# Two units' back transforms interleaved on four row groups, and evictions of 1024 columns, in a Fourier-layer kernel

## The chip, the cores and the metric

The kernel runs on the 8 cores of one Trainium2 chip, each with 8 of the 64 images, without communication. The metric is the device time of one execution in microseconds (us), that of the slowest core. The kernel before takes 286.99 us (median of 3 runs, 286.88 to 287.01).

## The reference

Four Fourier layers on 64x64 images with 32 channels, then a head to one channel, then two small transformer blocks (attention and a mixture of experts) on 64-wide tokens. What matters here is the loop over the layers:

```python
for i in range(L):                         # L = 4
    x1 = fourier_layer(h, fw[i])           # rfft2, 12 x 24 modes times weights, irfft2
    x1 = relu(conv1x1(x1, w1_w[i], w1_b[i]))
    x1 = conv1x1(x1, w2_w[i], w2_b[i])
    h = h + x1
h = relu(conv1x1(h, q1_w, q1_b))
h = conv1x1(h, q2_w, q2_b)
```

## The kernel before

The transforms are matmuls with DFT matrices. Values that need more than float16 are split in a high and a low part, so that one product is three (high by high, high by low, low by high). Each layer has a spectral stage (lift, transposes, mode mixing, mixing of channels) and then what is called here the **u stage**, which goes back to the image, applies the relu and goes forward again. The change is to the u stage.

The u stage works on 8 units (`OG`), each of 4 channels, two units to a pair:

- `t_product(l, p)`, one for a pair: 16 matmuls into the two banks of `T` (the inverse transform over x). ScalarE copies all 1024 columns as `t_h` (line 848), VectorE the rest as `t_l` (line 958).
- `u_product(l, n)`, one for a unit (line 579): 6 steps of 2 matmuls, 32 rows by 512 columns each (the inverse transform over y). The two of a step use different 32-row groups of the array and different PSUM banks: rows 0 to 63 for an even unit, rows 64 to 127 for an odd one. The steps 0 to 3 read `t_h`, 4 and 5 read `t_l` and wait for it. Even units go to the banks U0 and U1, odd ones to Q0 and Q1 (in the last layer to G0 and G1).
- ScalarE makes `r_h = relu(u)` in float16 (line 891) and VectorE `r_l`, what `r_h` left out (line 1023), each in two instructions of 512 columns, one for a bank.
- `g_product(l, n)` (line 603), in the layers 0 to 2: 24 matmuls of 48 columns, the forward transform over y of `r`; for each half of the unit it takes `r_h` twice and `r_l` once per block of columns. Its result goes by ScalarE to `g_full` (line 901), and GpSimd splits it into `gs_h` and `gs_l` (lines 351 and 353) for the units 0 to 5; ScalarE and VectorE do it for 6 and 7.
- `q_product(l, n)` (line 618): 12 matmuls of 64 rows, the head's share of this layer. For the layers 0 to 2 it is done in the next layer as filler where TensorE would wait (`fill`, 16 pieces); for layer 3 it is done in the u stage itself, in the place of `g_product`.

Every engine has its own queue, in the order of the program, and waits on semaphores. TensorE's order in the stage is written out by hand (line 702):

```python
for n in range(OG):
    u_product(l, n)
    if n % 2 == 0 and n // 2 + 1 < OG // 2:
        t_product(l, n // 2 + 1)
    if n >= 1 and l < L - 1:
        g_product(l, n - 1)
```

`u_product(l, n)` from n = 2 on waits until `r_l` of unit n - 2 is written, bank by bank, since it writes the banks that `r_l` reads. Unit 1 also waits for what used its banks before: in layer 0 for `grid_sb` (VectorE's copy of line 1010), in the layers 1 and 2 for `q_out` (ScalarE's two copies of line 883), in layer 3 for `wvo_sb` (line 1018). GpSimd's order over the layers is `q_split(0)`, `g_split(0)`, `q_split(1)`, `q_split(2)`, `g_split(1)`, `head_share(1)`, `q_split(3)`, `g_split(2)`, `head_share(2)`. `keep_warm` (line 459) issues matmuls of zeros that keep TensorE busy where it has nothing else.

## Time and profile before

| | |
|---|---|
| median of 3 runs | 286.99 us |
| the profiled execution | 287.88 us, 0.89 us over the median |
| its span, slowest core (core 6) | 285.9 us (1.98 us lie around it) |
| spans of the 8 cores | 278.2 to 285.9 us |
| TensorE busy | 271.3 us, 95% |
| VectorE, ScalarE, GpSimd busy | 166.3, 127.2 and 111.4 us |

One execution was profiled, and the page is that of its slowest core. All times in the trace are counted from the first instruction of that core. Lines are those of the kernel before. In names, `PE` is TensorE's matmul, `PEld` its weight load, `DVE` VectorE, `ACT` ScalarE, `POOL` GpSimd.

### The profile page before, as it was taken

The numbers are of one execution on the slowest core, as the hardware profiler recorded it, in microseconds if no ns is written. First come the engines' busy times: TensorE is split into PE (matmuls) and PEld (weight loads), VectorE is DVE, ScalarE is ACT, GpSimd is POOL, SyncE is SP. The second block draws the span as 40 slices with busy tenths as digits, with TensorE's granted clock in tenths as the row PEclk, the third lists the DMA queues.
The fourth block names the chain that finished last, engine by engine and source line by source line (L and its number), as shares of the span: only waits on it lengthen the run. The fifth ranks groups of instructions, "written<-read, shape, count | busy, mean of one in ns | idle before, by whom it ended". The sixth has DMA issues, their size and how long they took to land.

```text
span 285.9 us, 7252 instructions; the slowest of 8 cores (278.2 to 285.9 us)
## 1 busy us (share of the span) xinstructions
PE 271.3 (95%) x3115; PEld 183.3 (64%) x3115; DVE 166.3 (58%) x371; ACT 127.2 (44%) x241; POOL 111.4 (39%) x95
## 2 busy tenths in 40 slices
PE   8999899999999999999999989999999988999892
PEld 4779855668876565779846648797544345466452
DVE  5072658755446567372556673537375476787784
ACT  2042657742346568241648661445254441370240
POOL 5000069699400699300009999930000012173113
PEclk9999999999999999999999999999999989799999
DMA  6999700000180000000710000000000000000000
GB/s 142 318 289 357 224 1 2 3 2 2 37 284 14 2 2 2 2 0 2 236 59 1 3 2 3 2 2 0 2 0 2 0 0 2 0 3 0 0 2 18
DMA packets 3365, 14.50 MB, mean 51 GB/s; under 512 B 905, under 2 KB 1094, under 8 KB 3206
## 3 DMA queue, kind: packets, MB, share of 16 engines
q1 hardware_dynamic: 3248, 13.94, 15.5%
q8 instruction: 25, 0.41, 0.6%
q10 hardware_dynamic: 86, 0.09, 0.1%
q14 instruction: 6, 0.05, 0.1%
HBM read 13.91 MB, written 0.13 MB: 49 GB/s over the span
## 4 chain that ended last, share of the span: by engine, by line
PE 76%; DVE 13%; POOL 4%; ACT 3%; issue 2%; DMA 1%; DVEq 0%; ACTq 0%; POOLq 0%
PE bank_q L637 14%; DVE y_split L1005 6%; PE bank_u L599 6%; PE bank_q L459 5%; PE bank_g L541 5%; PE bank_q L599 4%; PE bank_u L541 4%; PE bank_t L576 4%; PE bank_g L615 3%; PE bank_g L512 3%; PE bank_t L541 3%; PE bank_t L650 2%; PE bank_g L599 2%; DVE r_l L1023 2%; PE bank_u L512 2%
## 5 line engine op out<-in xcount | busy, mean ns | idle before, releaser
L341 POOL TENSOR_TENSOR q_full<-pack_rest,q_w_spread 128x2048 f32<-128x2048 f32 x4 | 14.8, 3710 | 87.3 <-PE bank_q L637 53.9
L1023 DVE SCALAR_TENSOR_TENSOR r_l<-bank_u,r_h 128x512 f16<-128x512 f32 x32 | 20.6, 686 | 22.7 <-ACT r_h L891 22.6
L409 POOL TENSOR_TENSOR s_block_diagonal<-s_block_diagonal,minus_half 128x2 f32<-128x2 f32 x8 | 5.6, 696 | 58.3 <-DVE s_block_diagonal L1071 58.3
L459 PE MATMUL bank_q<-zeros 128*128 128x512 f16 x75 | 25.3, 472 | 0.9 <-DVE zeros L950 0.9
L637 PE MATMUL bank_q<-r_h,q_h 64*128 64x512 f16 x128 | 25.8, 380 | 0.0
L637 PE MATMUL bank_q<-r_l,q_h 64*128 64x512 f16 x128 | 25.5, 376 | 0.0
L637 PE MATMUL bank_q<-r_h,q_l 64*128 64x512 f16 x128 | 25.5, 376 | 0.0
L891 ACT ACTIVATE r_h<-bank_u 128x512 f16<-128x512 f32 x32 | 17.4, 595 | 15.7 <-PE bank_u L599 15.7
L958 DVE TENSOR_TENSOR t_l<-bank_t,t_h 128x1024 f16<-128x1024 f32 x16 | 19.6, 1225 | 7.4 <-ACT t_h L848 5.7
L615 PEld LDWEIGHTS bank_g<-pack_half,r_h 128*128 128x128 f16 x384 | 16.1, 96 | 6.8 <-issue 3.8
L576 PEld LDWEIGHTS bank_t<-pack_half,y_split 112*128 112x128 f16 x256 | 14.4, 98 | 8.8 <-issue 6.4
L615 PE MATMUL bank_g<-pack_half,r_l 128*128 128x48 f16 x192 | 17.7, 183 | 1.8 <-DVE r_l L1023 1.3
L576 PE MATMUL bank_t<-pack_half,y_split 112*128 112x128 f16 x256 | 17.9, 220 | 1.4 <-DVE y_split L1005 1.4
L615 PE MATMUL bank_g<-pack_half,r_h 128*128 128x48 f16 x384 | 18.9, 183 | 0.2
L848 ACT ACTIVATE t_h<-bank_t 128x1024 f16<-128x1024 f32 x16 | 16.4, 1026 | 5.6 <-PE bank_t L576 5.6
L353 POOL TENSOR_TENSOR gs_l<-mode_products,gs_h 128x384 f16<-128x384 f32 x18 | 18.0, 1000 | 1.4
L1023 DVE SCALAR_TENSOR_TENSOR r_l<-bank_q,r_h 128x512 f16<-128x512 f32 x24 | 15.4, 683 | 4.2 <-ACT r_h L891 4.2
L615 PEld LDWEIGHTS bank_g<-pack_half,r_l 128*128 128x128 f16 x192 | 15.0, 96 | 2.6 <-DVE r_l L1023 2.5
L599 PE MATMUL bank_u<-t_h,pack_half 32*128 32x512 f16 x128 | 16.6, 377 | 0.0
L346 POOL TENSOR_TENSOR q_l<-q_full,q_h 128x2048 f16<-128x2048 f32 x4 | 16.3, 4080 | 0.3
L863 ACT ACTIVATE s_block_diagonal<-bank_t 32x384 f32<-32x384 f32 x16 | 7.7, 481 | 18.8 <-PE bank_t L523 18.6
L541 PE MATMUL bank_g<-mode_weights,s_block_diagonal 128*64 128x64 f32 x256 | 15.9, 279 | 0.0
(268 smaller groups left out, 621.8 us busy)
## 6 DMA issues: line engine op xcount, KB each, us to landing
mode_weights<-in_w_modes SPq DMA_DIRECT2D x12, 768.0 KB, 7.9
mode_weights<-in_split SPq DMA_DIRECT2D x1, 2024.0 KB, 11.2
pack_rest<-in_rest SPq DMA_DIRECT2D x1, 831.5 KB, 13.9
head_acc<-in_x_head SPq DMA_DIRECT2D x4, 128.0 KB, 12.3
pack_half<-in_half SPq DMA_DIRECT2D x1, 312.0 KB, 13.8
pack_token<-in_token SPq DMA_DIRECT2D x1, 298.0 KB, 17.4
pack_fwd<-in_fwd SPq DMA_DIRECT2D x1, 160.0 KB, 2.9
pack_first<-in_first SPq DMA_DIRECT2D x1, 134.0 KB, 3.1
```

The costliest lines, as they stand in the source:

```text
L353: P.tensor_tensor(y_spectrum(t, 1, n), t.g_full[n % 2], y_spectrum(t, 0, n), ALU.subtract).then_inc(gp_low, 1)
L459: mm(bank[:], t.zeros[:].broadcast_to((128, 128)), t.zeros[:].broadcast_to((128, COLS)), start=True, stop=True)
L541: last = mm(o[:, :, j], t.s_bd[:, g, j, :, 2 * x3 + p], t.modes[l % 2][:, g, j, 2 * x3 + p], start=True, stop=True)
L576: last = mm(T[:, 128 * b:128 * b + 128], t.ys[0:112, b, 8 * p:8 * p + 8].rearrange("p a n -> p (a n)"), c["inv_x_h" if i == 0 else "inv_x_ ...
L599: last = mm(u_banks(l, n)[i][:], c["inv_y_" + b][own, 128 * k:128 * k + 128], t.t1[a][own, n // 2 % 2, k], start=(step == 0), stop=(step = ...
L615: last = mm(o, t.r[a][:, n, i, 128 * q:128 * q + 128], c["fwd_y_" + b], start=(a == 0 and b == "h"), stop=(a == 1))
L637: last = mm(QB[h][:], t.q[b][half, l % 2, 2 * n + i].rearrange("p m y -> p (m y)"), t.r[a][half, n, i], start=(first and i == 0 and step = ...
L848: A(t.t1[0][:, n % 2].rearrange("p k (b x) -> p k b x", x=S), T[:].rearrange("p (b k x) -> p k b x", k=2, x=S), cp).then_inc(t_high, 1)
L891: A(t.r[0][:, n, h], u_banks(l, n)[h][:], ACT.Relu).then_inc(r_high, 1)
L958: V.tensor_tensor(t.t1[1][:, n % 2].rearrange("p k (b x) -> p k b x", x=S), T[:].rearrange("p (b k x) -> p k b x", k=2, x=S), t.t1[0][:, n ...
L1005: V.tensor_tensor(t.ys[LO:LO + ROW, b, :, 0:KY], W1_BANKS[b // 2][64 * (b % 2):64 * (b % 2) + ROW, 0:C * KY].rearrange("p (a n) -> p a n", ...
L1023: V.scalar_tensor_tensor(t.r[1][:, n, h], u_banks(l, n)[h][:], 0.0, t.r[0][:, n, h], ALU.max, ALU.subtract).then_inc(r_low, 1)
```

## The change

1. `u_product` is replaced by two functions for a pair of units. `u_pair_first` issues steps 0 to 2 of the even unit, then in turn one step of the even unit (3, 4, 5) and one of the odd unit (0, 1, 2), so that four row groups and four banks are in use. `u_pair_second` issues steps 3 to 5 of the odd unit. `u_pair_first` stands where `u_product` of the even unit stood, `u_pair_second` where that of the odd unit stood.
2. The bank pairs U, G and Q become one tensor each, and `r_h` and `r_l` are made by one instruction of 1024 columns each.
3. `g_product` takes all 16 matmuls on `r_h` first and the 8 on `r_l` last.
4. `keep_warm` matmuls are added: 2 ahead of the last `g_product` of a layer and 2 inside it (into T0), and 3 after `head_weights` in layer 0.
5. GpSimd's order becomes `head_share(l)`, `g_split(l)`, `q_split(l + 1)` for l = 1, 2.

```diff
-WARM_START, WARM_FIRST, WARM_SECOND, WARM_FILL = 6, 1, 3, 1
+WARM_START, WARM_FIRST, WARM_SECOND, WARM_FILL, WARM_TAIL = 6, 1, 3, 1, 2
...
-                q_split(2)
-                g_split(1)
-                head_share(1)
-                q_split(3)
-                g_split(2)
-                head_share(2)
+                for l in range(1, L - 1):
+                    head_share(l)
+                    g_split(l)
+                    q_split(l + 1)
...
-                def u_product(l, n):
-
+                def u_ready(l, n):
 
                     pe.wait_ge(t_high, l * OG // 2 + n // 2 + 1)
...
+                    if n >= 2:
+
+                        pe.wait_ge(r_low, l * OG + n - 1)
+
+                def u_step(l, n, step):
+
+                    a, b, k = ((0, "h"), (0, "l"), (1, "h"))[step // 2] + (step % 2,)
+                    for i in range(2):
+                        own = slice(32 * (2 * (n % 2) + i), 32 * (2 * (n % 2) + i) + 32)
+                        last = mm(u_banks(l, n)[:, COLS * i:COLS * i + COLS], c["inv_y_" + b][own, 128 * k:128 * k + 128], t.t1[a][own, n // 2 % 2, k], start=(step == 0), stop=(step == 5))
+                    if step == 5:
+                        last.then_inc(u_ps, 1)
+
+                def u_pair_first(l, p):
+
+                    u_ready(l, 2 * p)
+                    for step in range(3):
+                        u_step(l, 2 * p, step)
+                    u_ready(l, 2 * p + 1)
+                    for step in range(3):
+                        if step == 1:
+                            pe.wait_ge(t_low, l * OG // 2 + p + 1)
+                        u_step(l, 2 * p, 3 + step)
+                        u_step(l, 2 * p + 1, step)
+
+                def u_pair_second(l, p):
+
+                    for step in range(3, 6):
+                        u_step(l, 2 * p + 1, step)
+
+                def g_product(l, n):
...
+                    pe.wait_ge(r_high, l * OG + n + 1)
+                    for a in range(2):
+                        if a == 1:
+                            if n == OG - 1:
+                                keep_warm(WARM_TAIL, T0)
+                            pe.wait_ge(r_low, l * OG + n + 1)
                         for i in range(2):
...
+                            for q in range(BQ):
+                                o = GB[n % 2][:, 96 * q:96 * q + 96].rearrange("p (m o) -> p m o", o=O4)[:, :, O2 * i:O2 * i + O2]
+                                for b in "hl" if a == 0 else "h":
...
                         head_weights()
+                        keep_warm(WARM_SECOND)
...
-                        u_product(l, n)
+                        if n % 2 == 0:
+                            u_pair_first(l, n // 2)
+                        else:
+                            u_pair_second(l, n // 2)
...
                     if l < L - 1:
+                        keep_warm(WARM_TAIL, T0)
                         g_product(l, OG - 1)
...
-                            for h in range(2):
-                                act.wait_ge(u_ps, 2 * (l * OG + n) + h + 1)
-                                if l > 0 and h == 0:
-
-                                    act.wait_ge(q_ps, (l - 1) * OG + n + 1)
-                                A(t.r[0][:, n, h], u_banks(l, n)[h][:], ACT.Relu).then_inc(r_high, 1)
+                            act.wait_ge(u_ps, l * OG + n + 1)
+                            if l > 0:
+
+                                act.wait_ge(q_ps, (l - 1) * OG + n + 1)
+                            A(t.r[0][:, n].rearrange("p i n -> p (i n)"), u_banks(l, n)[:], ACT.Relu).then_inc(r_high, 1)
...
-                            for h in range(2):
-                                dve.wait_ge(r_high, 2 * (l * OG + n) + h + 1)
-                                V.scalar_tensor_tensor(t.r[1][:, n, h], u_banks(l, n)[h][:], 0.0, t.r[0][:, n, h], ALU.max, ALU.subtract).then_inc(r_low, 1)
+                            dve.wait_ge(r_high, l * OG + n + 1)
```

TensorE's queue in layer 0 from unit 2 on, before (bank_u is the unit 2, bank_q the unit 3; a bracket is the wait of that instruction):

```order
L599 MATMUL bank_u<-t_h,pack_half 128x512 [waits r_low,t_high]
L599 MATMUL bank_u<-t_h,pack_half 128x512 [waits r_low]
L599 MATMUL bank_u<-t_h,pack_half 128x512 x6
L599 MATMUL bank_u<-t_l,pack_half 128x512 [waits t_low]
L599 MATMUL bank_u<-t_l,pack_half 128x512 x3
L576 MATMUL bank_t<-pack_half,y_split 128x128 [waits t_low]
L576 MATMUL bank_t<-pack_half,y_split 128x128 x15
```

and the same place after the change:

```order
L597 MATMUL bank_u<-t_h,pack_half 128x512 [waits r_low,t_high]
L597 MATMUL bank_u<-t_h,pack_half 128x512 x5
L597 MATMUL bank_u<-t_h,pack_half 128x512 [waits r_low,t_high]
L597 MATMUL bank_u<-t_h,pack_half 128x512
L597 MATMUL bank_q<-t_h,pack_half 128x512 x2
L597 MATMUL bank_u<-t_l,pack_half 128x512 [waits t_low]
L597 MATMUL bank_u<-t_l,pack_half 128x512
L597 MATMUL bank_q<-t_h,pack_half 128x512 x2
L597 MATMUL bank_u<-t_l,pack_half 128x512 x2
L597 MATMUL bank_q<-t_h,pack_half 128x512 x2
L574 MATMUL bank_t<-pack_half,y_split 128x128 [waits t_low]
L574 MATMUL bank_t<-pack_half,y_split 128x128 x15
```

The first six matmuls of unit 3 now stand ahead of the T product and of `g_product` of unit 1, and with them the wait for `r_l` of unit 1 (the second wait for r_low): the matmuls of unit 2 behind it wait too.

GpSimd's queue between the layers 0 and 1, as a difference (- before, + after):

```order
 L373 TENSOR_TENSOR head_acc<-head_acc,grid_part 128x512
-L341 TENSOR_TENSOR q_full<-pack_rest,q_w_spread 128x2048
-L344 CAST q_h<-q_full 128x2048
-L346 TENSOR_TENSOR q_l<-q_full,q_h 128x2048
+L359 TENSOR_TENSOR head_acc<-head_acc,d_spectrum 128x512 x2
 L351 CAST gs_h<-mode_products 128x96x4
```

The three instructions of `q_split(2)` leave the place ahead of `g_split(1)`, and the two of `head_share(1)` take it.

## Rows read from the trace of the kernel before

**Rows 1.** Stretches of core 6: length, busy PE, PEld, DVE, ACT, POOL (instructions), clock, DMA
```profile
61.40:95.20 33.80, 33.49 (x418) 25.82 (x416) 16.37 (x30) 13.42 (x26) 12.76 (x7) 1.00 0.21 71
95.20:116.00 20.80, 20.18 (x340) 12.27 (x340) 14.26 (x20) 15.15 (x29) 19.93 (x17) 1.00 0.01 2
116.00:149.80 33.80, 33.49 (x418) 25.83 (x416) 16.37 (x30) 13.41 (x26) 0.94 (x1) 1.00 0.18 63
```

**Rows 2.** The chain that ended last, layers 0 and 1: start, length, what
```profile
40.70 1.40 PE bank_u L599 x12
...
61.36 1.40 PE bank_q L637 x12
...
95.22 1.40 PE bank_u L599 x12
...
99.72 1.40 PE bank_u L599 x12
101.12 1.00 PE bank_t L576 x16
...
102.72 1.40 PE bank_q L599 x12
104.12 0.71 PE bank_g L615 x24
104.83 1.40 PE bank_u L599 x12
...
115.96 1.40 PE bank_q L637 x12
```

**Rows 3.** The same chain, layers 2 and 3
```profile
146.47 3.36 PE bank_q L637 x30
...
170.84 1.40 PE bank_q L637 x12
...
204.95 1.40 PE bank_u L599 x12
...
212.55 1.40 PE bank_q L637 x12
```

**Rows 4.** Timeline of TensorE, layer 1: start, length, runs of like instructions
```profile
99.66 1.04 PE L599 MATMUL bank_u<-t_h,pack_half 32*128 32x512 f16 x8
100.53 0.59 PE L599 MATMUL bank_u<-t_l,pack_half 32*128 32x512 f16 x4
```

**Rows 5.** Timeline of ScalarE, layers 1 and 2 (in brackets: idle before, what ended it)
```profile
97.65 1.02 ACT L848 ACTIVATE t_h<-bank_t 128x1024 f16<-128x1024 f32 x1
...
101.16 1.08 ACT L891 ACTIVATE r_h<-bank_u 128x512 f16<-128x512 f32 x2 [0.64 <-PE bank_u L599]
...
106.81 0.49 ACT L901 ACTIVATE mode_products<-bank_g 128x384 f32<-128x384 f32 x1 [1.57 <-POOL gs_l L353]
...
149.86 1.08 ACT L883 ACTIVATE d_spectrum<-bank_q 128x512 f32<-128x512 f32 x2 [2.32 <-PE bank_q L637]
```

**Rows 6.** Timeline of VectorE, layers 0, 1 and 3
```profile
41.15 0.28 DVE L1010 COPY grid_part<-bank_q 128x128 f32<-128x128 f32 x1
...
98.71 1.22 DVE L958 TENSOR_TENSOR t_l<-bank_t,t_h 128x1024 f16<-128x1024 f32 x1
99.85 1.28 DVE L1023 SCALAR_TENSOR_TENSOR r_l<-bank_q,r_h 128x512 f16<-128x512 f32 x2
...
114.19 1.29 DVE L1023 SCALAR_TENSOR_TENSOR r_l<-bank_q,r_h 128x512 f16<-128x512 f32 x2 [0.90 <-ACT r_h L891]
...
203.89 0.16 DVE L1018 TENSOR_TENSOR wvo_l<-bank_g,wvo_h 64x64 f16<-64x64 f32 x1
...
230.33 1.41 DVE L1037 TENSOR_TENSOR head_acc<-head_acc,bank_q 128x256 f32<-128x256 f32 x4 [0.82 <-PE bank_q L637]
```

**Rows 7.** Timeline of TensorE, layer 0 after `head_weights`, and the end of layer 1's u stage
```profile
32.20 0.49 PE L559 MATMUL bank_t<-pack_rest,y_spectrum 128*128 128x128 f32 x2 [0.89 <-DVE y_spectrum L995]
...
115.54 0.20 PE L615 MATMUL bank_g<-pack_half,r_l 128*128 128x48 f16 x1
```

More of the change, by code:

```diff
@@ L458, in keep_warm @@
                     for _ in range(count):
-                        mm(bank[:], t.zeros[:].broadcast_to((128, 128)), t.zeros[:].broadcast_to((128, COLS)), start=True, stop=True)
+                        mm(bank, t.zeros[:].broadcast_to((128, 128)), t.zeros[:].broadcast_to((128, COLS)), start=True, stop=True)
                 pe.wait_ge(warm, 1)
@@ L590, in u_product @@
                         pe.wait_ge(wvo_sb, 2)
-                    for step, (a, b, k) in enumerate((a, b, k) for a, b in ((0, "h"), (0, "l"), (1, "h")) for k in range(2)):
-                        if step == 4:
-                            pe.wait_ge(t_low, l * OG // 2 + n // 2 + 1)
-                        for i in range(2):
-                            if step == 0 and n >= 2:
-                                pe.wait_ge(r_low, 2 * (l * OG + n - 2) + i + 1)
-                            own = slice(32 * (2 * (n % 2) + i), 32 * (2 * (n % 2) + i) + 32)
-                            last = mm(u_banks(l, n)[i][:], c["inv_y_" + b][own, 128 * k:128 * k + 128], t.t1[a][own, n // 2 % 2, k], start=(step == 0), stop=(step == 5))
-                            if step == 5:
-                                last.then_inc(u_ps, 1)
+                    if n >= 2:
[20 more added lines that the diff above has]
+                        u_step(l, 2 * p + 1, step)
                 def g_product(l, n):
@@ L607, in g_product @@
                         pe.wait_ge(g_full, l * GP + n - 1)
[L608 to L615 removed]
+                    pe.wait_ge(r_high, l * OG + n + 1)
[4 more added lines that the diff above has]
+                            pe.wait_ge(r_low, l * OG + n + 1)
+                        for i in range(2):
+                            for q in range(BQ):
+                                o = GB[n % 2][:, 96 * q:96 * q + 96].rearrange("p (m o) -> p m o", o=O4)[:, :, O2 * i:O2 * i + O2]
+                                for b in "hl" if a == 0 else "h":
+                                    last = mm(o, t.r[a][:, n, i, 128 * q:128 * q + 128], c["fwd_y_" + b], start=(a == 0 and b == "h" and i == 0 and q == 0), stop=(a == 1 and i == 1 and q == BQ - 1))
                     last.then_inc(g_ps, 1)
```

36 lines of the change are left out of this document (15 added, 21 removed).

## The prediction

> **What bounds the kernel now.** I read the shares of busy time first: TensorE is busy 95% of the span, the next engine 58%. The table of stretches says the same of a u stage by itself: in 20.80 us of layer 1 TensorE is busy 20.18, GpSimd 19.93, ScalarE 15.15, VectorE 14.26, all at a granted clock of 1.00, which is the 2.4 GHz level [rows 1]. GpSimd's share needs the next view, the chain of waits, and there the u stage of layer 1 is a row of TensorE's own pieces, one behind the other: a pair of units takes from 99.72 to 104.83, 5.11 us, made of 1.40 for the even unit, 1.60 for the T product and the `g_product` between, 1.40 for the odd unit and 0.71 for its `g_product` [rows 2]. GpSimd is busy but late for nobody that matters: ScalarE once waited 1.57 us for it [rows 5], and the chain of layer 1 went on over TensorE. So the u stages are bound by TensorE, and they last 61.36 - 40.70 = 20.66 us in layer 0, 115.96 - 95.22 = 20.74 in layer 1 [rows 2], 170.84 - 149.83 (the end of the piece at 146.47) = 21.01 in layer 2, and 25.38 in layer 3, from 204.95 [rows 3] to VectorE's first sum at 230.33 [rows 6].
>
> **What it saves on TensorE.** Four steps of a unit take 100.53 - 99.66 = 0.87 us [rows 4], 0.217 a step, and each step is two matmuls on two row groups side by side. Six steps are 1.30; the 0.10 that is left of the 1.40 I take for the change from 32-row tiles to whole ones. The change puts three steps of the odd unit beside three of the even unit. If four groups run side by side as two do, a pair has 9 rounds and not 12, which saves 3 x 0.217 = 0.65 us, 16 times: 10.4 us. Four groups at once appear nowhere in the trace. The bounds are 0.217 for such a round (as for two) and 0.433 (two by two); below 0.217 nothing, since each matmul streams its 512 columns. I take 0.217, for the row it is nearest to: two groups with a bank each don't disturb one another.
>
> **What it adds: a wait in a new place.** The first step of the odd unit writes the banks from which VectorE reads the odd unit before it. Before, that step stood behind the T product and a `g_product`, and never waited. Now it stands ahead of both, and it is written in turn with the last steps of the even unit, so the wait for `r_l` holds all that follows in TensorE's queue. I call Y the time at which these shared rounds begin, and follow one turn from Y to the next in the layers 0 to 2:
> - three shared rounds and the change of tiles, 1.40 - 3 x 0.217 = 0.75;
> - T product and `g_product` of the odd unit before, 102.72 - 101.12 = 1.60 [rows 2];
> - `u_pair_second`: six steps were visible to ScalarE 101.16 - 99.66 = 1.50 after the first began [rows 4, 5], so three are after 1.50 - 0.65 = 0.85;
> - `r_h` in one piece of 1024 columns: `t_h` has this size and takes 1.02, and VectorE starts on it at 98.71, 0.04 after its end [rows 5, 6]: 1.06;
> - `r_l` in one piece: `t_l` has this size and takes 1.22 [rows 6]; from the end of `r_l` at 114.19 + 1.29 = 115.48 to TensorE's matmul at 115.54 [rows 6, 7] it is 0.06: 1.28.
>
> The sum is **5.54 us**. TensorE's own work in that turn is 0.75 + 1.60 + (0.65 + 0.10) + 0.71 + 0.65 = 4.46, so it stands idle 1.08 us in each turn, and the turn takes 0.43 more than the 5.11 of before. A second chain is nearly as long: `r_h` of the even unit is there at Y + 1.91, and VectorE then takes `r_l`, `t_l` and `r_l`, which follow one another by 99.85 - 98.71 = 1.14 [rows 6]: 1.91 + 1.14 + 1.14 + 1.28 = 5.47. It holds in the first turn, which has no `g_product` before `u_pair_second`.
>
> **Start and end of a stage.** The first shared rounds now also wait for what used the odd banks. In the layers 1 and 2 that is ScalarE's copy of the head's sums, which ends at 149.86 + 1.08 = 150.94 [rows 5], with 0.06 more 1.17 after the stage's start: Y0 = 1.17, and 0.52 of it is new idle time. In layer 0 it is VectorE's copy, at 41.15 + 0.28 = 41.43: Y0 = 0.79. In layer 3 it was done at 204.05 [rows 6], ahead of the stage: Y0 = 0.65. From the last Y to the end, in the layers 0 to 2: 0.75, `g_product` 0.71, 0.85, 1.06, 1.28, and the 8 matmuls on `r_l` with a change of tiles, 0.30 (before, 11 matmuls and this change took 115.96 - 115.54 = 0.42): 4.95. In layer 3 each turn has `q_product`, 1.40 [rows 3], and the T product with its changes, 1.00 [rows 2]: 0.75 + 1.00 + 1.40 + 0.85 + 1.06 + 1.28 = 6.34, where before it was 4 x 1.40 + 1.00 = 6.60. Its end is 0.75 + 1.40 + 0.85 + 1.06 + 1.28, then three rounds more (0.65) and 0.44 until VectorE has the sum: 6.43.
>
> **The other parts.** `r_h` and `r_l` as one piece each save little (1.02 for 1.08, 1.22 for 1.29), and TensorE is not waiting for their sum; what they cost is that `r_l` no longer starts on one half while ScalarE does the other, and that is in the turn above. `r_h` before `r_l` in `g_product` is the same 24 matmuls; I count it at nothing except at the end, where 16 of them lie under VectorE's `r_l`. The 4 added matmuls of zeros at the end, 4 x 0.22 = 0.87, lie in the wait of 0.85 + 1.06 + 1.28 less 0.75, 0.71 and 0.40 for the 16, some 1.3 us: nothing. If that wait were gone they would cost 0.87 a layer. The 3 after `head_weights`, 0.65, lie in a wait of 0.89 for VectorE [rows 7]: nothing. GpSimd's new order takes `q_split` off the head of the stage of the layers 1 and 2 and puts it behind. ScalarE's wait of 1.57 us [rows 5] goes; what it held up on TensorE was at most 21.01 - 20.66 = 0.35 us in layer 2, and this is in the sum, since I count from the measured 21.01. Behind the stage it meets the spectral stage, and there it costs nothing: the stretch of 33.80 us with 12.76 us of GpSimd in it is as long, and VectorE as busy in it (16.37 us), as that with 0.94 [rows 1]. No DMA is moved.
>
> **The sum.** A stage is Y0, a turn of 5.47, two of 5.54 and the end. Layer 0: 0.79 + 5.47 + 11.08 + 4.95 = 22.29, against 20.66: +1.63. Layer 1: 22.67 against 20.74: +1.93. Layer 2: 22.67 against 21.01: +1.66. Layer 3: 0.65 + 5.47 + 2 x 6.34 + 6.43 = 25.23 against 25.38: -0.15. Together +5.07 us. The profiled execution would go from 287.88 to 292.95; the median lies 0.89 below it, so I predict 286.99 + 5.07 = **292.1 us**. The saved 10.4 us are real work gone, and more comes back as waiting.
>
> **The rivals.**
> - *Four groups do not run at the pace of two.* For it: no row shows four, and each writes a bank of its own. Against: two side by side cost nothing. Each 0.1 us on a shared round comes back 48 times, since every one lies on the turn: halfway to two by two it is 292.1 + 48 x 0.108 = 297.3, and two by two, so that the change doesn't do what it says, 302.5. The Trainium skill's page "TensorE: Matmul & The Clock Gate", section "Part 3: Packing small matmuls", gives 3.07 as the measured gain of four row tiles with 512 columns; by that figure a shared round would be an estimated 4 x 0.217 / 3.07 = 0.283 us, and the time 48 x 0.066 = 3.2 us above mine, 295.3. No row here shows four tiles at once.
> - *Faster: the wait for `r_l` is not reached in time to matter.* From the first step of `u_pair_second` to the visible `r_l` I count 3.19 us, and TensorE has 0.75 + 0.71 + 0.65 = 2.11 us of work meanwhile. If it were 2.11 or less, the stages would stay bound by TensorE: 10.4 saved, less the new waits at the starts (0.52 twice and 0.14) and the longer ends (1.02 + 0.04 + 1.22 + 0.06 where `r_h` and `r_l` in halves took 0.63 + 1.29 + 0.06, so 0.36 in each layer) leaves 7.8 us: 279.2 us. At 2.76 a turn is as long as before; that is the point from which it decides. Against it: the three terms come from rows of the same sizes on the same engines, and they are short by 0.43 us.
> - *No change: the sums cancel.* The excess is 1.6 to 1.9 us a layer. Were the handovers shorter than the 0.04 to 0.10 that I took at each of six places and the starts hidden, a layer would lose 0.4 us and layer 3 gain more: 287 us.
>
> **How the numbers follow.** A measurement of this kernel can tell about 0.2% from no change, 0.6 us. The forecast has a chance of 0.74, four groups at a slower pace 0.13, the faster case 0.08, the sums that cancel 0.05. The first two are slower: 0.87. Faster 0.08, same 0.05. The range holds the forecast with 2.5 us below it, for handovers that are shorter and a turn of 5.3, and on the other side the first rival up to halfway, 297.0.
>
> **What would show it.** In the trace after: the first shared matmul of a turn preceded by idle TensorE of about 1.1 us that ended with `r_l` (0.4 in layer 3); turns of 5.5 us, and 6.3 in layer 3; TensorE busy some 10 us less; an idle time of 0.5 us for ScalarE's copies at the start of the layers 1 and 2; ScalarE no longer waiting for GpSimd. Shared rounds longer than 0.22 us would show the first rival. The prediction is wrong if the pairs follow one another at 4.5 us, or if the chain of waits leads through GpSimd in the u stages.

## The result and the profile after

The changed kernel takes **296.77 us** (median; 295.85 to 299.86) where the kernel before took 286.94 beside it. The two medians are 9.8 us apart. The ratio of all runs of the two is 1.039, with an interval of 1.034 to 1.044, which is 11.2 us (9.7 to 12.7). So it is slower, by about twice the 5.1 us that were predicted. The profiled execution took 295.85 us with a span of 294.1 on the slowest core, core 5.

The page of the profile after: the first line, the shares of busy time, TensorE's busy tenths and its granted clock in 40 slices, the shares of the chain by line, and three groups of section 5.

```profile
span 294.1 us, 7218 instructions; the slowest of 8 cores (290.3 to 294.1 us)
## 1 busy us (share of the span) xinstructions
PE 268.0 (91%) x3130; PEld 179.3 (61%) x3130; DVE 163.7 (56%) x339; ACT 126.3 (43%) x209; POOL 111.6 (38%) x95
...
PE   8999988899998898999997889999989988899893
...
PEclk9799989999999757999999999999999977999997
...
PE 66%; DVE 20%; ACT 8%; issue 2%; DMA 1%; POOL 1%; DVEq 0%
...
L1044 DVE SCALAR_TENSOR_TENSOR r_l<-bank_u,r_h 128x1024 f16<-128x1024 f32 x16 | 19.6, 1225 | 40.5 <-ACT r_h L913 40.5
L913 ACT ACTIVATE r_h<-bank_u 128x1024 f16<-128x1024 f32 x16 | 16.4, 1024 | 35.3 <-PE bank_u L597 35.3
L597 PE MATMUL bank_u<-t_h,pack_half 32*128 32x512 f16 x128 | 20.5, 398 | 10.6 <-DVE r_l L1044 9.4
```

VectorE has 20% of the chain that ended last and TensorE 66%, where they had 13% and 76% before. The single pieces of 1024 columns last what was taken for them, 1.02 us on ScalarE and 1.22 on VectorE. Two things are new. The matmuls of the back transform (L597) now have 10.6 us of idle TensorE ahead of them, and 9.4 of that ended with `r_l`: this is the predicted wait. And the row PEclk has a "7 5 7" in the middle, in its slices 14 to 16 (of 7.35 us each, so from 95.6 to 117.6), which is in the u stage of layer 1: stretches in which the clock that TensorE was granted is half of what it was before, called **falls** from here on. That was not predicted, and it also makes the busy time of TensorE look good: 268.0 us busy, only 3 us less than before, since the same matmuls are busy for longer at half clock and 15 matmuls of zeros were added.

**A stage at full clock.** TensorE, then ScalarE and VectorE, in the u stage of layer 2 on core 5, which runs from the first row to `q_product` at 178.14 (start, length, what; in brackets the idle time ahead and what ended it).

```profile
154.98 0.82 PE L597 MATMUL bank_u<-t_h,pack_half 32*128 32x512 f16 x6
156.32 0.39 PE L597 MATMUL bank_u<-t_h,pack_half 32*128 32x512 f16 x2 [0.52 <-ACT d_spectrum L906]
156.33 0.39 PE L597 MATMUL bank_q<-t_h,pack_half 32*128 32x512 f16 x2
156.54 0.39 PE L597 MATMUL bank_u<-t_l,pack_half 32*128 32x512 f16 x2
156.56 0.38 PE L597 MATMUL bank_q<-t_h,pack_half 32*128 32x512 f16 x2
156.75 0.39 PE L597 MATMUL bank_u<-t_l,pack_half 32*128 32x512 f16 x2
156.77 0.38 PE L597 MATMUL bank_q<-t_h,pack_half 32*128 32x512 f16 x2
157.08 1.07 PE L574 MATMUL bank_t<-pack_half,y_split 112*128 112x128 f16 x16
...
161.87 0.39 PE L597 MATMUL bank_u<-t_h,pack_half 32*128 32x512 f16 x2 [1.23 <-DVE r_l L1044]
...
165.69 0.82 PE L597 MATMUL bank_u<-t_h,pack_half 32*128 32x512 f16 x6
167.52 0.39 PE L597 MATMUL bank_u<-t_h,pack_half 32*128 32x512 f16 x2 [1.01 <-DVE r_l L1044]
...
173.17 0.39 PE L597 MATMUL bank_u<-t_h,pack_half 32*128 32x512 f16 x2 [1.01 <-DVE r_l L1044]
...
176.37 0.37 PE L633 MATMUL bank_g<-pack_half,r_l 128*128 128x48 f16 x8 [0.41 <-DVE r_l L1044]
...
178.14 0.39 PE L655 MATMUL bank_q<-r_h,q_h 64*128 64x512 f16 x2
```

```profile
155.09 1.09 ACT L906 ACTIVATE d_spectrum<-bank_q 128x512 f32<-128x512 f32 x2 [2.32 <-PE bank_q L655]
...
165.10 1.02 ACT L913 ACTIVATE r_h<-bank_q 128x1024 f16<-128x1024 f32 x1
```

```profile
163.79 1.23 DVE L1044 SCALAR_TENSOR_TENSOR r_l<-bank_u,r_h 128x1024 f16<-128x1024 f32 x1 [2.06 <-ACT r_h L913]
164.93 1.21 DVE L980 TENSOR_TENSOR t_l<-bank_t,t_h 128x1024 f16<-128x1024 f32 x1
166.15 1.22 DVE L1044 SCALAR_TENSOR_TENSOR r_l<-bank_q,r_h 128x1024 f16<-128x1024 f32 x1
...
175.09 1.23 DVE L1044 SCALAR_TENSOR_TENSOR r_l<-bank_u,r_h 128x1024 f16<-128x1024 f32 x1 [2.06 <-ACT r_h L913]
```

How to read them: the shared rounds begin at 156.32, 161.87, 167.52 and 173.17, so the turns are 5.55, 5.65 and 5.65 us. In a shared round four matmuls start within 0.02 us (156.32 and 156.33, and two of each), and the next round follows after 0.215 us (156.32, 156.54, 156.75). That is the 0.217 of two groups alone [rows 4]: **four row groups run at the pace of two**. The idle time ahead of a turn is 1.01 us, and it ends 0.15 us after VectorE's `r_l` (166.15 + 1.22 = 167.37, then 167.52).

This stage lasts 178.14 - 154.98 = 23.16 us. At full clock the stages have the same length on every core that shows one: 22.77 in layer 0, 23.16 in the layers 1 and 2, 25.56 in layer 3, together 94.65. Before, all eight cores had 20.66, 20.74, 21.01 and 25.45 by the same count, together 87.86. So at full clock the stages are **6.8 us** longer, where 5.1 were predicted: this is the new waiting less the work that the shared rounds save.

**A stage at half clock.** Core 5 again, the u stage of layer 1: stretches of it, with length, busy time of PE, PEld, DVE, ACT, POOL, granted clock and DMA, then four rows of TensorE inside the second stretch.

```profile
93.30:99.60 6.30, 5.04 (x72) 2.52 (x70) 3.04 (x3) 4.41 (x6) 3.12 (x4) 1.00 0.01 3
99.60:113.30 13.70, 13.11 (x144) 7.98 (x146) 5.97 (x6) 6.46 (x8) 4.03 (x6) 0.50 0.00 1
113.30:121.10 7.80, 6.38 (x128) 3.66 (x124) 4.61 (x5) 4.33 (x6) 5.38 (x7) 1.00 0.01 2
```

```profile
100.19 0.61 PE L597 MATMUL bank_u<-t_h,pack_half 32*128 32x512 f16 x2 [1.23 <-DVE r_l L1044]
...
100.57 0.66 PE L597 MATMUL bank_u<-t_l,pack_half 32*128 32x512 f16 x2
...
101.00 0.66 PE L597 MATMUL bank_u<-t_l,pack_half 32*128 32x512 f16 x2
...
101.59 1.89 PE L574 MATMUL bank_t<-pack_half,y_split 112*128 112x128 f16 x16
```

From 99.6 to 113.3 the granted clock is 0.50, the level of 1.2 GHz. A round takes 0.43 us there (100.57 to 101.00), the T product 1.68 (from 101.59 to the next piece at 103.27), and the first turn 8.1 us. TensorE has hardly any idle time in it (13.11 us busy of 13.70), because it is slower than the `r_l` that it would wait for, and the clock comes back while it is busy. This stage takes 27.81 us, 4.65 more than at full clock. The other falls in u stages are of 3.4 us each, and each costs about 1.5 (24.25 for 22.77 in layer 0, 26.20 for 23.16 with two of them). Every core has such a fall in one to three of its u stages; the kernel before has none in a u stage, on any core: its stage in [rows 1] has 1.00, with TensorE busy 20.18 us of 20.80. In the stage at full clock here, it is busy 18.87 of 23.16:

```profile
154.98:178.14 23.16, 18.87 (x342) 11.13 (x341) 13.45 (x12) 14.88 (x20) 12.43 (x15) 1.00 0.01 2
```

The profiled execution doesn't give the 9.8 us as one sum. The u stage of layer 0 begins at 33.7 to 40.6 us before and at 34.7 to 37.4 after, by core, and the slowest core of before is one of the late ones (40.6). On core 5 the four stages take 13.0 us more, and it began 5.6 us earlier. `fill_wait` below separates the clock from the waits better.

### The profile page after: what moved, and what is told of

It reads as the page before. It is cut to its first block, busy times and chain, and to the rows that moved or that the text cites. A ratio compares the mean times of both kernels' runs of the same rounds, so it can differ in the third digit from the quotient of the medians.

```text
span 294.1 us, 7218 instructions; the slowest of 8 cores (290.3 to 294.1 us)
## 1 busy us (share of the span) xinstructions
PE 268.0 (91%) x3130; PEld 179.3 (61%) x3130; DVE 163.7 (56%) x339; ACT 126.3 (43%) x209; POOL 111.6 (38%) x95
## 4 chain that ended last, share of the span: by engine, by line
PE 66%; DVE 20%; ACT 8%; issue 2%; DMA 1%; POOL 1%; DVEq 0%
PE bank_q L655 12%; DVE r_l L1044 9%; PE bank_u L597 6%; ACT r_h L913 5%; PE bank_g L539 5%; DVE y_split L1027 5%; PE bank_q L457 4%; PE bank_u L539 4%; PE bank_t L574 3%; PE bank_t L539 2%; PE bank_g L510 2%; DVE t_l L980 2%; PE bank_g L633 2%; PE bank_t L668 2%; ACT y_split L897 2%
## 5 line engine op out<-in xcount | busy, mean ns | idle before, releaser
L1044 DVE SCALAR_TENSOR_TENSOR r_l<-bank_u,r_h 128x1024 f16<-128x1024 f32 x16 | 19.6, 1225 | 40.5 <-ACT r_h L913 40.5
L913 ACT ACTIVATE r_h<-bank_u 128x1024 f16<-128x1024 f32 x16 | 16.4, 1024 | 35.3 <-PE bank_u L597 35.3
L597 PE MATMUL bank_u<-t_h,pack_half 32*128 32x512 f16 x128 | 20.5, 398 | 10.6 <-DVE r_l L1044 9.4
L359 POOL TENSOR_TENSOR head_acc<-head_acc,d_spectrum 128x512 f32<-128x512 f32 x4 | 5.0, 1265 | 47.2 <-ACT d_spectrum L906 47.2
L574 PE MATMUL bank_t<-pack_half,y_split 112*128 112x128 f16 x256 | 20.4, 237 | 1.4 <-DVE y_split L1027 1.4
L351 POOL CAST gs_h<-mode_products 128x384 f16<-128x384 f32 x18 | 9.0, 502 | 30.3 <-ACT mode_products L923 30.3
L871 ACT ACTIVATE t_h<-bank_t 128x1024 f16<-128x1024 f32 x16 | 16.4, 1024 | 8.0 <-PE bank_t L574 8.0
L597 PEld LDWEIGHTS bank_u<-t_h,pack_half 32*128 32x128 f16 x128 | 5.4, 93 | 23.5 <-issue 21.2
L633 PEld LDWEIGHTS bank_g<-pack_half,r_h 128*128 128x128 f16 x384 | 12.7, 100 | 7.6 <-issue 5.5
L597 PE MATMUL bank_q<-t_h,pack_half 32*128 32x512 f16 x96 | 16.8, 434 | 0.0
L1044 DVE SCALAR_TENSOR_TENSOR r_l<-bank_q,r_h 128x1024 f16<-128x1024 f32 x12 | 14.7, 1222 | 3.0 <-ACT r_h L913 3.0
```

What stands on the lines that cost most here:

```text
L574: last = mm(T[:, 128 * b:128 * b + 128], t.ys[0:112, b, 8 * p:8 * p + 8].rearrange("p a n -> p (a n)"), c["inv_x_h" if i == 0 else "inv_x_ ...
L597: last = mm(u_banks(l, n)[:, COLS * i:COLS * i + COLS], c["inv_y_" + b][own, 128 * k:128 * k + 128], t.t1[a][own, n // 2 % 2, k], start=(s ...
L633: last = mm(o, t.r[a][:, n, i, 128 * q:128 * q + 128], c["fwd_y_" + b], start=(a == 0 and b == "h" and i == 0 and q == 0), stop=(a == 1 an ...
L871: A(t.t1[0][:, n % 2].rearrange("p k (b x) -> p k b x", x=S), T[:].rearrange("p (b k x) -> p k b x", k=2, x=S), cp).then_inc(t_high, 1)
L913: A(t.r[0][:, n].rearrange("p i n -> p (i n)"), u_banks(l, n)[:], ACT.Relu).then_inc(r_high, 1)
L1044: V.scalar_tensor_tensor(t.r[1][:, n].rearrange("p i n -> p (i n)"), u_banks(l, n)[:], 0.0, t.r[0][:, n].rearrange("p i n -> p (i n)"), AL ...
```

## The experiments

Where nothing else is said, each is the changed kernel with the edit shown. The kernel before ran again beside each group of experiments, with medians of 285.74 to 287.06, so two kernels of different groups are better compared by their ratios than by their medians. "Stages" are the layers 0 to 3 at full clock, each from its first back-transform matmul to the first `q_product` behind the last `g_product`, in layer 3 to 0.44 us after the last matmuls of `q_product`.

| kernel | median us | ratio to before, interval | stages at full clock | falls in u stages |
|---|---|---|---|---|
| the changed kernel | 296.77 | 1.039 (1.034 to 1.044) | 22.77, 23.16, 23.16, 25.56 | all cores |
| no_interleave | 285.97 | 0.999 (0.995 to 1.004) | 20.98, 20.97, 20.97, 26.28 | none |
| halves | 291.68 | 1.020 (1.013 to 1.026) | 22.09, –, 22.47, 24.05 | all cores |
| fill_wait | 294.16 | 1.026 (1.021 to 1.031) | 22.77, 22.62, 22.62, 25.67 | none |
| old_pool | 297.08 | 1.036 (1.030 to 1.041) | –, 23.16, 23.16, 25.56 | all cores |
| interleave_only | 292.75 | 1.022 (1.015 to 1.028) | 22.06, 22.45, 22.45, 24.05 | all cores |
| no_fillers | 297.90 | 1.039 (1.033 to 1.046) | 22.77, 23.16, 23.16, 25.56 | all cores |
| t_ahead | 293.58 | 1.025 (1.020 to 1.031) | 20.46, 20.46, 20.46, 25.13 | all cores |
| t_ahead_halves | 288.03 | 1.006 (1.003 to 1.009) | –, 19.37, 19.37, 23.65 | all cores |
| t_ahead_warm | 282.17 | 0.988 (0.982 to 0.994) | 19.37, 19.37, 19.37, 23.49 | none |
| t_ahead_no_shared | 287.47 | 1.004 (0.999 to 1.008) | 20.11, 20.11, 20.12, 25.45 | none |
| t_ahead_adjacent | 283.65 | 0.992 (0.988 to 0.996) | 19.73, 19.74, 19.74, 23.67 | none |

A dash is where no core was without a fall. In the kernels named t_ahead... one T product (1.00 us) stands ahead of the first back transform, outside the stage as counted: in all five in the layers 0 to 2, in layer 3 in the first two alone. There 1.00 has to be added before a stage is compared with before.

**no_interleave: everything but the shared rounds.**

```diff
-                        if n % 2 == 0:
-                            u_pair_first(l, n // 2)
-                        else:
-                            u_pair_second(l, n // 2)
+                        u_ready(l, n)
+                        for step in range(6):
+                            if step == 4:
+                                pe.wait_ge(t_low, l * OG // 2 + n // 2 + 1)
+                            u_step(l, n, step)
```

> The change with the six steps of each unit in the order of before (no shared rounds); all other parts as changed. Theory (the wait for r_l ahead of the shared rounds sets the turn, and the idle time it makes lets the clock fall): TensorE bounds the stages again at 5.1 us a pair, no stretch at half clock in the u stages, the stage ends 0.3 us later than before for the evictions in one piece: 287.9 us, 287.2 to 289.0. Rival (the evictions of 1024 columns or GpSimd's order cost the time): 292 us or more.

The loss goes with this edit: 285.97 us, ratio 0.999, whose interval holds 1. That is even below the range expected. No core has a fall of the clock in a u stage. Of the 6.8 us, 5.5 go with the shared rounds. The stages still sum to 1.3 us more than before (0.3 and 0.2 in the layers 0 and 1, nothing in layer 2, 0.8 in layer 3), which belongs to the other parts of the change; the time of the whole kernel doesn't show that much (the interval ends at 1.004, 1.2 us). So most of the longer stages, and all falls in them, come with the shared rounds and what they wait for.

**halves: `r_h` and `r_l` in two pieces of 512 again.** The semaphore counts are doubled to match.

```diff
-                            act.wait_ge(u_ps, l * OG + n + 1)
-                            if l > 0:
+                            for h in range(2):
+                                act.wait_ge(u_ps, 2 * (l * OG + n) + h + 1)
+                                if l > 0 and h == 0:
...
-                            A(t.r[0][:, n].rearrange("p i n -> p (i n)"), u_banks(l, n)[:], ACT.Relu).then_inc(r_high, 1)
+                                A(t.r[0][:, n, h], u_banks(l, n)[:, COLS * h:COLS * h + COLS], ACT.Relu).then_inc(r_high, 1)
...
-                            dve.wait_ge(r_high, l * OG + n + 1)
+                            for h in range(2):
+                                dve.wait_ge(r_high, 2 * (l * OG + n) + h + 1)
```

> The change with r_h and r_l in two instructions of 512 columns each. Theory: r_l of the odd unit is there 0.36 us earlier, so a turn at full clock takes 5.3 us and not 5.65, and a stage of the layers 0 to 2 some 21.7 us and not 23.2; with full clock 288 us, with one or two stretches of half clock in the slowest core 290 to 293 us. Rival (the turn is set by TensorE or by VectorE's throughput): turns of 5.6 and 296 us.

VectorE on core 3, one turn:

```profile
45.25 1.29 DVE L1046 SCALAR_TENSOR_TENSOR r_l<-bank_u,r_h 128x512 f16<-128x512 f32 x2 [1.62 <-ACT r_h L914]
46.70 1.23 DVE L981 TENSOR_TENSOR t_l<-bank_t,t_h 128x1024 f16<-128x1024 f32 x1 [0.16 <-ACT t_h L871]
47.84 1.28 DVE L1046 SCALAR_TENSOR_TENSOR r_l<-bank_q,r_h 128x512 f16<-128x512 f32 x2
```

The total, 291.68, is in the range expected, but the turn is 5.49 us (shared rounds at 43.78, 49.27, 54.76) and not the 5.3 expected. The idle time ahead of it falls from 1.01 to 0.85. The rows say why: `r_l`, `t_l` and `r_l` follow one another with 0.16 us between at most, and the last begins when VectorE is through with `t_l`. The second chain of the prediction, that of VectorE, has taken over. Splitting the evictions gets back 0.7 us in a stage of the layers 0 to 2 and 1.5 in layer 3.

**fill_wait: matmuls of zeros in the wait.** They write the even unit's bank just before its first step, and change no result.

```diff
                     u_ready(l, 2 * p)
+                    if p > 0:
+                        keep_warm(4 if l < L - 1 else 1, U0)
+                    elif 0 < l < L - 1:
+                        keep_warm(2, U0)
                     for step in range(3):
```

> The change with matmuls of zeros into the even unit's banks ahead of its step 0: four in each turn of the layers 0 to 2, one in layer 3, two at the start of the layers 1 and 2, some 0.2 us less than the measured waits. Theory (idle TensorE lets the clock fall, and the waits themselves stay): turns of 5.65 us as in the change, granted clock 1.00 in all u stages on all cores, 293.7 us, 293 to 294.5, and spans that differ less from core to core. Rival (the clock falls for another reason, as the four groups at once): 296 to 299 us and half clock as before. Rival (the waits are no waits of TensorE's queue): each filler adds its own time, 300 us.

TensorE on core 5 around one turn of layer 2, and the stretch of the stage:

```profile
165.50 0.36 PE L637 MATMUL bank_g<-pack_half,r_l 128*128 128x48 f16 x8
165.70 1.03 PE L457 MATMUL bank_u<-zeros 128*128 128x512 f16 x4
166.66 1.35 PE L597 MATMUL bank_u<-t_h,pack_half 32*128 32x512 f16 x8
167.63 0.39 PE L597 MATMUL bank_q<-t_h,pack_half 32*128 32x512 f16 x2
```

```profile
149.97:172.59 22.62, 21.47 (x353) 11.86 (x353) 13.46 (x12) 14.45 (x20) 12.43 (x15) 1.00 0.01 2
```

With zeros the turn is still 5.65 us (the first `bank_q` matmuls at 161.98 and 167.63), since the way over `r_h` and `r_l` sets it. But TensorE is busy 21.47 us of 22.62, and the granted clock is 1.00 in all u stages of all eight cores. Four row groups still run at once here, so it isn't they that let the clock fall. The kernel is faster than the changed one, by 2.6 us by the medians (294.16 for 296.77) and by 3.7 by the ratios (1.026 for 1.039). Its loss against before, 7.1 us (7.5 by the ratio), is about what the stages give: 93.68 and 2 x 0.54 for the zeros ahead of the stages of the layers 1 and 2, less 87.86, is 6.9. So the loss is **some 7 us of waiting (what is left of it after the work saved) and some 3 to 4 us of half clock**.

**old_pool: GpSimd's old order.**

```diff
-                for l in range(1, L - 1):
-                    head_share(l)
-                    g_split(l)
-                    q_split(l + 1)
+                q_split(2)
+                g_split(1)
+                head_share(1)
+                q_split(3)
+                g_split(2)
+                head_share(2)
```

> The change with GpSimd's order of before (q_split ahead of g_split in the layers 1 and 2). Theory (GpSimd's order is worth little): ScalarE waits once in each of the layers 1 and 2 for gs_l, up to 1 us late in the stage; within 1 us of the change, 296 to 298 us. Rival (the new order hides a larger cost): 299 us or more; rival (the new order itself costs time behind the stage): 295 us or less.

297.08 us and the same stages at full clock: no effect of the order shows here.

**interleave_only: the kernel before with the shared rounds alone.** Evictions, forward transform, GpSimd and fillers are those of before.

```diff
-                        u_product(l, n)
+                        if n % 2 == 0:
+                            u_pair_first(l, n // 2)
+                        else:
+                            u_pair_second(l, n // 2)
```

> The kernel before with the shared rounds alone: evictions of 512 columns, g_product's order, GpSimd's order and fillers as before. Theory (the shared rounds with their wait are the loss, and the other parts matter only through the length of the wait): turns of 5.3 us and stretches of half clock in the u stages, as in the version of the change with evictions in halves (291.7 us): 290.5 to 294. Rival (the other parts together cost something of their own): 289 or less.

292.75 us, ratio 1.022: the shared rounds by themselves bring 2.2 of the 3.9%, and the clock falls too (stages of 23.7 for 22.45). The rest comes only when the evictions in one piece are put to them: `no_interleave` has these pieces without shared rounds and loses nothing. The stages are those of `halves`, so the order inside `g_product`, GpSimd's order and the fillers at the stage's end, which are in `halves` and not here, are worth nothing together.

**no_fillers: without the added `keep_warm`.**

```diff
-WARM_START, WARM_FIRST, WARM_SECOND, WARM_FILL, WARM_TAIL = 6, 1, 3, 1, 2
+WARM_START, WARM_FIRST, WARM_SECOND, WARM_FILL, WARM_TAIL = 6, 1, 3, 1, 0
...
-                        keep_warm(WARM_SECOND)
```

> The change without the added matmuls of zeros at the stage's end and after head_weights. Theory (they lie in waits): the same length of each stage at full clock, 22.8 and 23.2 us; 295.5 to 299 us, as the change. Rival (the fillers delay the last g_product): stages 0.4 us or more shorter, 295 or less. Rival (they hold the clock up): more stretches of half clock, 299 or more.

297.90 us, ratio 1.039, as with them. The stages at full clock are the same to 0.01 us, so the added matmuls cost nothing there, as predicted. For the clock they only move the places where it falls: without them it falls on seven cores at the end of a stage (at 61.0, 119.3 and 176.6 us, for instance), and with them it doesn't fall there, but in more of the stages (15 of 32 with a fall, 9 without the fillers). Most of the idle time is at the turns, and the fillers stand at the ends.

**t_ahead: the T product one pair further ahead.** If the wait for `r_l` is the fault, work that doesn't need `r_l` should stand between. Here the T product of pair 1 is issued before the stage, and that of pair p + 2 after `g_product` of the even unit of pair p. ScalarE's and VectorE's parts of it move in the same way.

```diff
                     fill(5)
+                    t_product(l, 1)
                     for n in range(OG):
...
-                        if n % 2 == 0 and n // 2 + 1 < OG // 2:
-                            t_product(l, n // 2 + 1)
...
+                        if n % 2 == 1 and n // 2 + 2 < OG // 2:
+                            t_product(l, n // 2 + 2)
```

> The change with the T product moved one pair ahead: that of pair 1 before the stage's first unit, that of pair p + 2 behind g_product of unit 2p, with t_h and t_l at the matching places of ScalarE's and VectorE's queues. It takes 1.0 us of TensorE's work out of the loop from the shared rounds to u_pair_second and puts it in the wait. Theory: a turn is 0.75 + 0.71 + 0.85 + 1.06 + 1.28 + 0.15 = 4.8 us in the layers 0 to 2 with 0.25 idle, and bound by TensorE at 5.95 us in layer 3; stages of 20.8 us and 23.2 us; granted clock 1.00; 285 us, 283.5 to 286.5. Rival (the turn is bound by something else, ScalarE or VectorE): turns over 5.3 us, 289 us or more.

This missed: 293.58 us. The stage is even shorter than expected, 20.46 (20.8 expected), but the T product of 1.00 now stands ahead of it; I had compared the two stages as if they held the same work. From the first back transform of layer 1 to that of layer 2 it is 97.69 to 153.01 = 55.32 us on core 0, against 54.60 on core 6 before. By stages, with the 1.00 added, it is 2.7 us more than before. The rest is the clock: core 7 takes 24.41 for 20.46 in layer 0 and 26.69 for 25.13 in layer 3, 5.5 us. TensorE is busy 17.34 us of 20.46 in a stage at full clock, 85%, hardly more than the 81% of the changed kernel. The waits are now mostly ahead of `g_product`, for `r_h` and `r_l` of the unit just done.

**t_ahead_halves: the same with pieces of 512**, the edits of `halves` and of `t_ahead` together.

> As t_ahead, with r_h and r_l in two instructions of 512 columns. Theory: the loop is 4.4 us and TensorE's own work 4.55 us a turn, so the shared rounds give what they save; stages of 19.4 us in the layers 0 to 2 and 22.9 in layer 3, clock 1.00: 280.5 us, 279.5 to 282.5, faster than the kernel before and than the change. Rival (another wait takes over, as t_h or g_copied): 284 us or more.

Core 0, three stretches around the u stage of layer 0:

```profile
38.89:43.40 4.51, 2.94 (x62) 1.93 (x61) 3.35 (x5) 3.55 (x6) 4.43 (x2) 1.00 0.02 4
43.40:53.60 10.20, 10.20 (x112) 5.58 (x111) 4.64 (x7) 5.21 (x9) 5.45 (x7) 0.50 0.01 2
```

A miss by 7.5 us in the time, though as expected in the stages of the layers 1 and 2: 19.37 on all eight cores, where 19.4 was expected. The error is of the same two kinds as in `t_ahead`: the T product outside the stage (4 x 1.00), and the clock. The rows show its fall: after 4.51 us in which TensorE was busy for 2.94, the clock is 0.50 for 10.2 us, and the stage takes 23.5 us. In layer 0 all cores have a fall, in layer 3 seven of eight, near the places where the waits now are.

**t_ahead_warm: zeros at those places.** In layer 3 the T product of pair 1 goes behind the first shared rounds, where a wait of 2.2 us was.

```diff
                     fill(5)
-                    t_product(l, 1)
+                    if l == 0:
+                        keep_warm(2)
+                    if l < L - 1:
+                        t_product(l, 1)
                     for n in range(OG):
...
+                        if n == 0 and l == L - 1:
+                            t_product(l, 1)
+                        if n == 1 and l < L - 1:
+                            keep_warm(4 if l == 0 else 3, G1)
                         if n >= 1 and l < L - 1:
                             g_product(l, n - 1)
```

> t_ahead_halves with matmuls of zeros where TensorE stood idle at the head of a stage (two more ahead of the second T product of layer 0, four ahead of g_product of unit 0 in layer 0 and three in the layers 1 and 2), and in layer 3 with the T product of pair 1 behind the first shared rounds, where it fills 1.0 of the 2.2 us in which TensorE waited for r_l of unit 0. Theory (what t_ahead_halves lost to its forecast is half clock that followed idle TensorE in the layers 0 and 3): granted clock 1.00 in all u stages, stages of 19.4 us in the layers 0 to 2 and 23.3 in layer 3; 281 us, 280 to 282.5, faster than the kernel before by 1.5 to 2.3%. Rival (the clock falls in layer 0 for another reason): 286 us or more.

```profile
span 279.5 us, 7306 instructions; the slowest of 8 cores (276.5 to 279.5 us)
...
PE 262.7 (94%) x3142; PEld 178.1 (64%) x3142; DVE 165.6 (59%) x371; ACT 128.8 (46%) x241; POOL 111.9 (40%) x95
```

**282.17 us, ratio 0.988 (0.982 to 0.994): faster than both kernels.** The time is in the range expected, the gain of 1.2% a little under the 1.5 to 2.3% that went with it. All u stages have the same length on all cores, 19.37 and 23.49, with a granted clock of 1.00. In layer 0 only zeros were added, and they end the falls; in layer 3 there are none, and there it is the T product in the wait that does. The stages agree with the gain: 19.37 + 1.00 less 20.66, 20.74 and 21.01, and 23.49 less 25.45, is -3.3 us in all; the ratio makes it -3.5, the two medians -4.7. TensorE's busy time is 8.6 us less than before, 262.7 for 271.3.

**t_ahead_no_shared: the same without the shared rounds**, with the edit of `no_interleave`.

> t_ahead_warm with the six steps of each unit in the order of before (no shared rounds written). Theory (the shared rounds are what shortens the stages once nothing waits for r_l): TensorE bounds the stages at 5.1 us a pair, 20.5 to 21 us a stage and 26 in layer 3; 286 us, 284.5 to 287.5. Rival (the T product ahead is the gain by itself): within 1 us of t_ahead_warm.

287.47 us, no different from before. So it is the shared rounds that bring the gain, 5.3 us by the medians (287.47 to 282.17), 4.5 by the ratios and 4.2 by the stages, once nothing waits ahead of them, and not the T product's new place.

**t_ahead_adjacent: the twelve steps of a pair without any taking of turns.** All six of the even unit, then all six of the odd one.

```diff
+                        if n % 2 == 0:
+                            for m in (n, n + 1):
+                                u_ready(l, m)
+                                for step in range(6):
+                                    if step == 4:
+                                        pe.wait_ge(t_low, l * OG // 2 + m // 2 + 1)
+                                    u_step(l, m, step)
```

> t_ahead_warm with both units of a pair one behind the other, six steps and six steps, nothing interleaved in the program, at the place of the even unit. In the trace of t_ahead_halves matmuls of the odd unit start beside the even unit's first three steps, ahead of their place in the program. Theory (each row group takes its next matmul as soon as it is free, whatever the order written among the groups): the 24 matmuls of a pair take 6 or 7 rounds of 0.217 us where r_l is there, and the time is within 2 us of t_ahead_warm, 280 to 284. Rival (the order written is what lets four groups run at once): 12 rounds a pair, 286 us or more.

TensorE on core 0, layer 1:

```profile
101.01 0.82 PE L597 MATMUL bank_u<-t_h,pack_half 32*128 32x512 f16 x6
101.46 0.39 PE L597 MATMUL bank_q<-t_h,pack_half 32*128 32x512 f16 x2
101.67 0.38 PE L597 MATMUL bank_u<-t_h,pack_half 32*128 32x512 f16 x2
101.69 0.38 PE L597 MATMUL bank_q<-t_h,pack_half 32*128 32x512 f16 x2
```

283.65 us, 1.5 more than with the order written by hand, and still faster than before. Although all twelve `bank_u` matmuls are written ahead of the first `bank_q`, the first two `bank_q` matmuls start at 101.46, beside the third step of the even unit, and from there on four groups run together. The whole pair takes 1.85 us (101.01 to the `g_product` at 102.86), where twelve steps one behind the other would be 12 x 0.217 = 2.6. The odd unit's row groups don't wait for the even unit's.

## Why the prediction was right in sign and short in size

- *The new wait.* Right. The idle time ahead of a turn, ended by `r_l`, was put at 1.08 us and is 1.01; in layer 3 it was put at 0.4 and is 0.32, in two of the three turns.
- *The turn* was put at 5.54 and is 5.65. The term that was too small is the handover at its end: I took 0.06 us from `r_l` to the matmul [rows 6, 7], and it is 0.15. The 0.06 was that of a matmul of `g_product`, and there it is still so (175.09 + 1.23 = 176.32, then 176.37 in the stage above); ahead of a back transform it is 0.15, in `halves` too (47.84 + 1.28 = 49.12, then 49.27). Why the two differ isn't settled. In layer 3 it is 6.45 for 6.34, by the same term. The first turn, 5.47, is 5.55.
- *The start* was put at 1.17 in the layers 1 and 2 and is 1.34: half of the difference is the same handover, half that ScalarE's copies end later in the stage (ScalarE is done at 155.09 + 1.09 = 156.18, and the first matmul comes at 156.32). The end was put at 4.95 and is 4.97.
- *These small terms together.* A stage of the layers 0 to 2 is 0.5 us longer than predicted, that of layer 3 0.3: 6.8 us where 5.1 was forecast. This is the smaller part of the miss. An error of 0.1 us in a handover counts here some fifteen times.
- *The granted clock* has no term in the sum. **This is the step that failed:** the clock was put at nothing without a reason, and it cost some 3 to 4 us. I read 1.00 in [rows 1] and priced each instruction at that rate, although I had worked out that TensorE would stand idle for a fifth of each turn, and all rows with a granted clock of 1.00 were of stages in which it hardly stood idle. `fill_wait` shows that it is the idle time that does it: zeros in the waits, the turn unchanged, no fall in a u stage on any core, 2.6 us less (3.7 by the ratios). The Trainium skill's page "TensorE: Matmul & The Clock Gate" says under "A second HAM failure mode: psum-queue depth-cycling" that short idle times between groups of matmuls, as they come with going round the PSUM banks, can make the clock go back and forth. The trace agrees with that: 1.01 to 1.23 us of waiting for a bank in each turn, and stretches of 0.50.
- *Four groups at the pace of two.* Right, 0.215 us a round; the first rival falls. The figure of 3.07 for four row tiles that the Trainium skill's page "TensorE: Matmul & The Clock Gate" gives under "Part 3: Packing small matmuls", which would have given 0.283, is not borne out here: four matmuls in the time of one are a gain of four.
- *The faster rival* (the wait isn't reached) was refuted for this kernel, but it is what happens in `t_ahead_warm`: there the turn is 4.84 us (98.13 to 102.97), under the 5.11 of before. But some 3.5 us came of the 7.8 that this rival gave, and one reason is that `g_product` then waits for `r_l` of the unit right ahead of it (0.21 us at 101.77 on core 0, in this turn).
- *GpSimd's order, the order inside `g_product`, the added fillers* were priced at nothing or next to it. `old_pool`, `interleave_only` and `no_fillers` agree. GpSimd no longer delays ScalarE, as predicted, and no gain from it shows.
- *The pieces of 1024 columns* were said to cost in the turn and at the end. `halves` shows 5.1 us between the two kernels (296.77 to 291.68). The stages at full clock give 3.6 of it: 0.7 in each of three, 1.5 in layer 3. The rest isn't resolved; falls are in 22 of the 32 stages of `halves` and in 15 of the changed kernel's, but none of them is as long as the 13.7 us.
- *What was taken to show it* was there, but for one: TensorE's busy time fell by 3.3 us and not by 10. The matmuls at half clock are longer, and the forecast of 10 also left out that the 15 added matmuls of zeros are busy time, 15 x 0.22 = 3.3 us.

What stays open: why the first fall comes in one layer on one core and in another on the next, and why it lasted 13.7 us on core 5 and 3.4 on most. The experiments show that idle time brings it and that zeros prevent it, not how much idle time can be borne: `t_ahead_warm` bears some (18.18 us busy of 19.37 in layer 1) without a fall.

## What to carry to other kernels

Staggering independent chains over row groups paid here only when the wait that it moves forward was covered. Follow the buffer that the pulled-forward step writes, add up the round trip over the engines that empty it, shorten it (here evictions in halves), put work in between that doesn't need it (here the next T product), and fill what is left. With the first two of these the kernel was still 0.6% slower than before, with all three it is 1.2% faster; the last two without the first were not tried. And when a change leaves TensorE idle for part of each turn, give the granted clock a term of its own in the sum (a fall of 3.4 us cost 1.5 here), or fill the wait with matmuls of zeros.

## What the hardware showed that was not expected

- **The clock falls although no single wait is long.** With three waits of 1.0 to 1.2 us and one or two of 0.4 to 0.5 in a stage, the granted clock goes to 0.50 for 3.4 us at a time, once for 13.7, in 15 of the 24 stages of the layers 0 to 2; the other nine have the same waits and keep 1.00 (in the layers 1 and 2 23.16 us, TensorE busy for 18.87). With zeros in the waits, busy 21.47 of 22.62, all 24 keep it.
- **Matmuls on other row groups start ahead of matmuls written before them.** In `t_ahead_warm` the first eight matmuls of the even unit are written ahead of the odd unit's, and on core 0 the odd unit's first pair starts beside the first pair of them, 0.09 us later:

```profile
98.13 0.39 PE L597 MATMUL bank_u<-t_h,pack_half 32*128 32x512 f16 x2
98.22 0.39 PE L597 MATMUL bank_q<-t_h,pack_half 32*128 32x512 f16 x2
98.36 0.38 PE L597 MATMUL bank_u<-t_h,pack_half 32*128 32x512 f16 x2
98.45 0.38 PE L597 MATMUL bank_q<-t_h,pack_half 32*128 32x512 f16 x2
```

  The Trainium skill's page "TensorE: Matmul & The Clock Gate", section "Part 3: Packing small matmuls", says that matmuls start and end in the order of the program. In these rows and in those of `t_ahead_adjacent` the starts don't keep to it, so the measurement decides; the ends are modelled and can't tell. The changed kernel does it too, in layer 3, where nothing holds the odd unit (core 5; `bank_g` is the odd unit there):

```profile
212.25 0.39 PE L597 MATMUL bank_u<-t_h,pack_half 32*128 32x512 f16 x2
212.28 0.39 PE L597 MATMUL bank_g<-t_h,pack_half 32*128 32x512 f16 x2
```

- **A back-transform matmul starts 0.15 us after the end of the instruction that it waits for**, one of `g_product` 0.05 to 0.06.
